# Perceiver layer on one core: other order of the cross-attention's value and probability matmuls, other owners of two copies, other PSUM banks, fewer dummy matmuls

**Trace summary.** One profiled execution on the slowest core, in us unless ns is written; L12 is line 12 of the kernel. 1 busy time (PEld: TensorE's weight loads), 2 busy tenths in 40 slices (PEclk: granted clock), 3 DMA queues, 4 the chain that ended last, 5 costly groups with the idle time before them and its releaser, 6 DMA issues.

```text
span 68.4 us, 1153 instructions
## 1 busy us (share of the span) xinstructions
PE 59.2 (87%) x374; PEld 47.6 (70%) x374; DVE 35.7 (52%) x132; ACT 24.9 (36%) x65; POOL 10.3 (15%) x42
## 2 busy tenths in 40 slices
PE   5998689989599959999798989999999999969700
PEld 1255637967444629996596559999999999958500
DVE  1006699469999898979987760011123011411620
ACT  0615176598116526220316634542350532400000
POOL 5881640001434000000006600000000000000000
PEclk9999999999999999999999999999999999999999
DMA  0799799999730000000000000000000000000032
GB/s 0 236 345 336 206 316 415 422 415 405 302 113 0 0 0 0 0 0 0 0 0 0 5 0 10 0 0 0 0 0 0 0 0 0 0 10 0 0 89 79
DMA packets 3239, 6.33 MB, mean 93 GB/s; under 512 B 416, under 2 KB 1696, under 8 KB 3232
## 3 DMA queue, kind: packets, MB, share of 16 engines
q1 hardware_dynamic: 2800, 5.71, 23.3%
q10 hardware_dynamic: 432, 0.52, 2.1%
HBM read 5.97 MB, written 0.26 MB: 91 GB/s over the span
## 4 chain that ended last, share of the span: by engine, by line
PE 62%; DVE 16%; DMA 7%; issue 5%; ACT 2%; POOL 2%; SPq 1%; DVEq 0%; POOLq 0%
PE bank L924 14%; PE bank L911 14%; DMA x_sb<-in_x 7%; PE bank L810 4%; PE bank L805 4%; PE bank L936 4%; DVE pv L578 3%; PE bank L884 3%; PE bank L860 3%; PE bank L722 3%; PE bank L794 2%; PE bank L931 2%; PE bank L865 2%; POOL rstd L280 2%; DVE nscore L439 1%
## 5 line engine op out<-in xcount | busy, mean ns | idle before, releaser
L385 ACT ACTIVATE hid<-bank 128x336 f32<-128x336 f32 x16 | 7.2, 451 | 10.8 <-PE bank L911 9.8
L924 PE MATMUL bank<-hid,w_sb 128*128 128x168 f32 x64 | 10.5, 307 | 0.5 <-DVE yT L634 0.5
L911 PE MATMUL bank<-xg,w_sb 128*128 128x168 f32 x64 | 10.3, 307 | 0.3 <-DVE xg L629 0.3
L634 DVE COPY yT<-bank 128x168 f32<-128x168 f32 x8 | 2.7, 333 | 14.8 <-PE bank L924 14.8
L924 PEld LDWEIGHTS bank<-hid,w_sb 128*128 128x128 f32 x64 | 9.4, 190 | 0.7 <-issue 0.7
L911 PEld LDWEIGHTS bank<-xg,w_sb 128*128 128x128 f32 x64 | 9.4, 190 | 0.5 <-issue 0.5
L296 POOL TENSOR_TENSOR rstd<-mv,half 128x1 f32<-128x1 f32 x4 | 2.2, 551 | 15.3 <-DVE mv L495 15.3
L684 PE MATMUL bank<-const-float32-0.0 128*32 128x512 f32 (+1 forms) x6 | 3.7, 769 | 0.8 <-PEq L1024 0.8
L860 PE MATMUL bank<-ident,pv 128*128 128x128 f32 x32 | 4.2, 278 | 0.0
L860 PEld LDWEIGHTS bank<-ident,pv 128*128 128x128 f32 x32 | 3.8, 192 | 0.5 <-DVE pv L578 0.5
L316 ACT ACTIVATE prob<-nscore,nbias,nrstd 128x128 f32<-128x128 f32 x8 | 3.9, 488 | 0.4 <-DVE nbias L443 0.3
(11 more groups left out here) (122 smaller groups left out, 104.8 us busy)
## 6 DMA issues: line engine op xcount, KB each, us to landing
w_sb<-in_w SPq DMA_DIRECT2D x8, 512.0 KB, 11.4
row_sb<-in_rows SPq DMA_DIRECT2D x1, 384.0 KB, 7.1
ws_sb<-in_w_self SPq DMA_DIRECT2D x1, 320.0 KB, 4.7
ctx_sb<-in_ctxT SPq DMA_DIRECT2D x1, 256.0 KB, 3.1
xT_sb<-in_xT ACTq DMA_DIRECT2D x1, 256.0 KB, 4.3
x_sb<-in_x SPq DMA_DIRECT2D x1, 256.0 KB, 4.5
out<-acc SPq DMA_DIRECT2D x2, 128.0 KB, 2.6
wqk_sb<-in_w_qk ACTq DMA_DIRECT2D x1, 128.0 KB, 3.3
```

Source lines behind the costliest of these rows:

```text
L385: a.activation(hidr[:, e % 2, 2 * c:2 * c + 2], bank[HR_BANK[e % 2][c]][:, 0:2 * WIDE].rearrange("p (c n) -> p c n", c=2), ACT.Gelu).then_ ...
L634: v.tensor_copy(yT[:, :, e], bank[YT_BANK][:, 0:WIDE].rearrange("p (t n) -> p t n", n=CELL)).then_inc(s["yT_done"], 1)
L911: last = mm(bank[HR_BANK[e % 2][c // 2]][:, c % 2 * WIDE:(c % 2 + 1) * WIDE], w1_sb[:, e, c * 128:(c + 1) * 128], xg[:, e].rearrange("p t ...
L924: last = mm(bank[YT_BANK][:, 0:WIDE], w2_sb[:, e, c], hidr[:, e % 2, c], start=(c == 0), stop=(c == FC - 1))
```

**Timings so far.**

| what | value |
|---|---|
| time, median of 3 runs | 72.47 us (71.53 to 72.59) |
| time of the profiled execution | 72.31 us |
| its span in the trace | 68.4 us |
| PE busy | 59.2 us (87%), 374 matmuls |
| DVE busy | 35.7 us (52%) |
| ACT busy | 24.9 us (36%) |
| GpSimd busy | 10.3 us (15%) |
| granted TensorE clock | full speed in every slice |
| chain that ended last | PE 62%, DVE 16%, DMA 7%, issue 5%, ACT 2%, GpSimd 2% |

**Reference program.**

```python
x = x + xattn(layernorm(x), ctx, ctx)   # 2 heads of 64, causal mask, softmax, Wp, bp
x = x + attn(layernorm(x))              # w_tor, in_proj (q, k, v), 16 heads of 8, attention over the
                                        # 4 slices, plus a toroidal bias, out_w
x = x + ffn(layernorm(x))               # 8 experts 128->512->128, GELU, top 2 per token, weighted, bias
# ffn: xs = xf[tokens sorted by expert]; h = gelu(ragged_dot(xs, w1)); ys = ragged_dot(h, w2) * weight
#      out = zeros.at[tok].add(ys)
```

**Modification.**

- PE's order in the cross-attention: `values(0)` comes ahead of `scores(3)`; it no longer waits for the rank's readers but for the first query copy. The matmul for `wqkv` moves from ahead of `values(0)` to behind `probs_out(0)`. The wait for the rank's readers goes to `probs_out(0)`, whose bank the rank now shares.
- ACT copies both halves of the values (the second was DVE's); `probs_by_key(0)` comes ahead of `values_out(0)`, and the copy of `wqkv` behind `both(3)` and `probs_by_key(2)`.
- DVE no longer makes `take` of slice 1 ahead of the residual loop; slices 1 and 2 are made in its last pass and slice 3 behind it.
- The banks of rank, bqkv, the xo outputs, xnT and qkv(3) are redistributed.
- ACT's third copy of `takeT` comes behind the first exponential of the self-attention.
- Two of the four dummy matmuls between the gathers are left out.
- The last expert's output goes to bank 1 in place of bank 7, and so does not wait for the copy of the expert before.

```diff
@@ -50,16 +50,16 @@
     WQC_BANK = 0
     KEY_BANK = [1, 2]
     QUERY_BANK = [3, 4]
-    RANK_BANK = 4
+    RANK_BANK = 0
     SCORE_BANK = [[5, 6], [1, 2], [5, 6], [1, 2]]
     PROBT_BANK = [5, 6, 1, 2]
     FOLD_BANK = [0, 7]
     VP_BANK = [3, 4]
-    XO_BANK = [0, 7, 3, 4]
+    XO_BANK = [0, 3, 5, 4]
     WQKV_BANK = 7
-    BQKV_BANK = 3
-    XNT1_BANK = [1, 5, 1, 5]
-    QKV_BANK = [6, 2, 0, 7]
+    BQKV_BANK = 4
+    XNT1_BANK = [1, 7, 1, 7]
+    QKV_BANK = [6, 2, 0, 3]
     X2_BANK = [3, 4]
     WARM_BANK = 2
     TURN_BANK = [1, 5, 1]
@@ -69,7 +69,7 @@
     GATHER_BANK = [0, 1, 5, 6]
     GATHER_REST = 7
     HR_BANK = [[0, 1], [5, 6]]
-    YT_BANK = 7
+    YT_BANK = [7] * 7 + [1]
     YS_BANK = [[2, 2], [2, 2], [2, 0]]
 
     XNT2_BANK = [0, 3, 4, 6]
@@ -335,14 +335,15 @@
                 a.activation(fold_sb[:, h], bank[FOLD_BANK[h]][:, 0:D], ACT.Copy).then_inc(s["fold_done"], 1)
             both(0)
             both(1)
+            probs_by_key(0)
             values_out(0)
-            probs_by_key(0)
             both(2)
             probs_by_key(1)
+            values_out(1)
+            both(3)
+            probs_by_key(2)
             act.wait_ge(s["wqkv_ps"], 1)
             a.activation(wqkv_sb[:].rearrange("p a d -> p (a d)"), bank[WQKV_BANK][:, 0:3 * D], ACT.Copy).then_inc(s["wqkv_done"], 1)
-            both(3)
-            probs_by_key(2)
             probs_by_key(3)
 
             def turned(k):
@@ -363,8 +364,9 @@
                     .then_inc(s["qkv_done"], 1)
             turned(0)
             turned(1)
-            turned(2)
             for i in range(2):
+                if i == 1:
+                    turned(2)
                 act.wait_ge(s["scd_done"], i + 1)
                 part = slice(0, 3) if i == 0 else slice(3, S)
                 a.activation(expd[:, part].rearrange("p q k h -> p (q k h)"), scd[:, part].rearrange("p q k h -> p (q k h)"), ACT.Exp, scale=QSCALE).then_inc(s["expd_done"], 1)
@@ -467,10 +469,6 @@
             v.tensor_scalar(code[:], code0[:], CODE, None, ALU.add).then_inc(s["code_done"], 1)
 
             slots_taken(0)
-            dve.wait_ge(s["vp_ps"], 2)
-            v.tensor_copy(vp_sb[:, 2:S].rearrange("p s h d -> p (s h d)"), bank[VP_BANK[1]][:]).then_inc(s["vp_late"], 1)
-            slots_taken(1)
-
 
             def row_sums(t):
                 dve.wait_ge(s["exp_done"], XH * (t + 1))
@@ -534,10 +532,11 @@
                     dve.wait_ge(s["x1_done"], w + 1)
                     norm_stats(1, x1[:, w], w)
                 if w == S:
+                    slots_taken(1)
                     slots_taken(2)
-                    slots_taken(3)
                 if w:
                     norm_apply(1, x1[:, w - 1], w - 1)
+            slots_taken(3)
             products(0, 1, 0, 2)
             products(1, 2, 0, 2)
             head_sums(0, 1, 0, 2, 1)
@@ -631,7 +630,7 @@
 
                 def by_feature(e):
                     dve.wait_ge(s["yT_ps"], e + 1)
-                    v.tensor_copy(yT[:, :, e], bank[YT_BANK][:, 0:WIDE].rearrange("p (t n) -> p t n", n=CELL)).then_inc(s["yT_done"], 1)
+                    v.tensor_copy(yT[:, :, e], bank[YT_BANK[e]][:, 0:WIDE].rearrange("p (t n) -> p t n", n=CELL)).then_inc(s["yT_done"], 1)
 
                 def gated(k, t0, t1):
                     if k >= 2:
@@ -713,8 +712,7 @@
                 if VP_BANK[i] == BQKV_BANK:
                     pe.wait_ge(s["bias_done"], 1)
                 else:
-                    pe.wait_ge(s["most_done"], 1)
-                    pe.wait_ge(s["code_done"], 1)
+                    pe.wait_ge(s["query_done"], 1)
                 pe.wait_ge(s["rows_in"], 16)
                 pe.wait_ge(s["ident_done"], 1)
                 for t in (2 * i, 2 * i + 1):
@@ -738,13 +736,10 @@
             scores(2)
             pe.wait_ge(s["picked_done"], 1)
             pe.wait_ge(s["tri_done"], 1)
+            pe.wait_ge(s["fold_done"], XH)
             mm(bank[RANK_BANK][:, 0:S * E], tri_b[:], picked[:].rearrange("p t e -> p (t e)"), start=True, stop=True)
             mm(bank[RANK_BANK][:, S * E:2 * S * E], ones_b[:], picked[:].rearrange("p t e -> p (t e)"), start=True, stop=True)\
                 .then_inc(s["rank_ps"], 1)
-            scores(3)
-            pe.wait_ge(s["fold_done"], XH)
-            mm(bank[WQKV_BANK][:, 0:3 * D], ws_sb[:, 0], ws_sb[:, 1:4].rearrange("p a d -> p (a d)"), start=True, stop=True).then_inc(s["wqkv_ps"], 1)
-            pe.wait_ge(s["ident_done"], 1)
 
             def probs_turned(t):
                 pe.wait_ge(s["score_done"], XH * (3 if t < 2 else 4))
@@ -755,20 +750,21 @@
 
             def probs_out(t):
                 pe.wait_ge(s["probT_done"], t + 1)
-                pe.wait_ge(s["vp_done"], 1)
-                if t == 1:
-                    pe.wait_ge(s["wqkv_done"], 1)
-                elif t >= 2:
-                    pe.wait_ge(s["vp_late"], 1)
+                pe.wait_ge(s["vp_done"], t // 2 + 1)
+                if t == 0:
+                    pe.wait_ge(s["most_done"], 1)
+                    pe.wait_ge(s["code_done"], 1)
                 for h in range(XH):
                     last = mm(bank[XO_BANK[t]][:, h * D:(h + 1) * D], probT[:, t, h], vp_sb[:, t, h], start=True, stop=True)
                 last.then_inc(s["xo_ps"], 1)
 
             values(0)
+            scores(3)
             probs_turned(0)
             values(1)
             probs_turned(1)
             probs_out(0)
+            mm(bank[WQKV_BANK][:, 0:3 * D], ws_sb[:, 0], ws_sb[:, 1:4].rearrange("p a d -> p (a d)"), start=True, stop=True).then_inc(s["wqkv_ps"], 1)
             probs_turned(2)
             probs_out(1)
             probs_turned(3)
@@ -776,6 +772,8 @@
 
             def transpose_1(t):
                 pe.wait_ge(s["xn_done"], t + 1)
+                if t == 1:
+                    pe.wait_ge(s["wqkv_done"], 1)
                 tr(bank[XNT1_BANK[t]][:, 0:B], xn[1][:, t], ident[:]).then_inc(s["xnT_ps"], 1)
 
             def chunk(t, k):
@@ -891,7 +889,7 @@
 
             for t in range(S):
                 gather(t)
-                if t < S - 2:
+                if t == 0:
                     keep_warm(GATHER_WARM)
             pe.wait_ge(s["most_done"], 1)
             fullest = pe.alloc_register("fullest_for_pe")
@@ -916,12 +914,12 @@
                 def expert_out(e):
                     pe.wait_ge(w2_in[e // 2], 16)
                     pe.wait_ge(s["hr_done"], 2 * (e + 1))
-                    if e:
+                    if e == 0:
+                        pe.wait_ge(s["xg_act"], 3)
+                    elif YT_BANK[e] == YT_BANK[e - 1]:
                         pe.wait_ge(s["yT_done"], e)
-                    else:
-                        pe.wait_ge(s["xg_act"], 3)
                     for c in range(FC):
-                        last = mm(bank[YT_BANK][:, 0:WIDE], w2_sb[:, e, c], hidr[:, e % 2, c], start=(c == 0), stop=(c == FC - 1))
+                        last = mm(bank[YT_BANK[e]][:, 0:WIDE], w2_sb[:, e, c], hidr[:, e % 2, c], start=(c == 0), stop=(c == FC - 1))
                     last.then_inc(s["yT_ps"], 1)
 
                 def by_slot(k, t):
```

More of the change, by code:

```diff
@@ L193, in perceiver_layer @@
         rstd_done idx_done mask_zeroed mask_done slot_done tor_zeroed tor_done pick_done pickw_done
-        gate_done      qkv_done expr_done x2b_done fold_done vp_ps vp_done vp_late
+        gate_done      qkv_done expr_done x2b_done fold_done vp_ps vp_done
         score_done exp_done probT_ps probT_done wqkv_ps wqkv_done bqkv_ps bqkv_done turn_ps turn_done xnT_ps xnT_done
```

**Estimate beforehand.** Limits alternate: PE's order, DVE's residual loop and self-attention, then PE from the gathers on. Terms 0.85 + 0.35 + 0.4 + 0.5 = 2.1 us, less 0.2 us for new waits, about 1.9 us: 70.6 us, range 69.8 to 71.7.

**Effect.** Change in run time: -3.8%.

| | before | after |
|---|---|---|
| time, median (lowest to highest) | 72.41 us (71.53 to 72.59) | 69.58 us (69.47 to 69.67) |
| ratio, 95% interval | | 0.9623 [0.9551, 0.9694] |
| span of the profiled execution | 68.4 us | 66.2 us |
| its time less its span | 72.31 - 68.36 = 3.95 us | 69.67 - 66.18 = 3.49 us |
| PE's records: matmuls, weight loads and separate waits | 808 | 806 |

What follows compares the result with a forecast made beforehand.

Steps and rivals of the forecast that it cites:

- The values first on PE: Cross-attention: values ahead of the wqkv matmul start the residual loop's regular rhythm about 1.0 us earlier; front 0.85 us gained.
- a slot matrix behind the loop: Behind DVE's residual loop: the 0.44 us matrix fills a 0.32 us wait for qkv and costs about 0.15 us beyond.
- The extra copy on ACT: Cross-attention: ACT takes another copy of 0.6 us, becomes nearly tight; granted as free.
- The exponential ahead of the third takeT copy: Self-attention: DVE idled 0.35 us for ACT's exponential behind the takeT copy; 0.35 us gained, on the path.
- Two dummies fewer between the gathers: Gathers: two dummy matmuls of 0.43 us together lie on the chain and go; taken as 0.4 us gained.
- The normed slices arrive in time: Gathers: normed slices hold nothing up once the dummies go, so 0.4 us of their 0.43 us is taken.
- The last expert's wait: End: the last expert waited for the copy at 60.12 us; 0.5 us with its latency, all on the path.
- 0.2 us were held back for new waits in ACT's order: ACT's tight order: an allowance of 0.2 us for new waits, taken off the 2.1 us sum.
- The granted clock stays full: Whole kernel: the granted clock was expected to stay full; no time was given to it.
- thinner PE work ahead of the experts: First two experts: lost clock, with some 1.1 us lost in front, would end near 74 us; slower by over 2%: 0.04.

Runs made afterwards that it cites:

- the front of the changed kernel alone: Changed kernel with gather dummies, last expert's bank and third takeT copy put back as before; only cross-attention order, banks and slot matrices differ: 69.51 us against 72.73 us.
- all the rest alone: Kernel before with only two gather dummies fewer, last expert in bank 1 and third takeT copy behind the first exponential: 70.58 us, ratio 0.9712.

**Why the prediction was right in direction and missed its range.**

The kernel went from 72.41 to 69.58 us, 2.83 us, where 1.9 us were forecast (70.6 us, at best 69.8). The main cause is the shorter schedule, which is 2.3 us of it: the last output copy, a point that both timelines share, came 2.28 us earlier, and the profiled span fell from 68.4 to 66.2 us. Some 0.5 us came from the time outside the span, 3.95 us in the profiled execution before and 3.49 us after, for which the prediction had no term. Of the schedule the largest part, 0.82 us by the first product of the self-attention (1.0 us with the starts levelled), is the cross-attention; with the front of the changed kernel alone the span fell by 0.85 us, with all the rest alone by 1.45 us.

Point by point:

- **The values first on PE bring the residual loop 1.0 us forward, less 0.15 us for a slot matrix behind the loop.** Right in sum, in part by luck. The first residual went from 15.45 to 14.43 us. PE's first output ended at 14.31 us where 13.9 us were forecast, the second at 15.62 us where 15.6 us were forecast. The 0.15 us for the matrix did not show: it ended where qkv arrived, and with it moved back DVE idled 0.32 us at that place. But the loop itself gave back 0.2 us of its lead, 1.02, 0.94 and 0.84 us at its first three residuals, which no step had. The extra copy on ACT was free, as forecast.
- **PE's order or DVE's lighter load?** In the changed kernel PE's order sets the first residual: DVE waited 0.54 us for PE ahead of it. The slot matrix is not what gained: the kernel before with only the slot matrices moved took 72.73 us, the same as the kernel before beside it, its second residual at 16.72 us where it had been at 16.67 us; and with the matrix put back ahead of the changed kernel's loop the first residual followed PE's first output by 0.12 us, as without it. The other part of DVE's relief, its 0.69 us copy of the second half of the values, was not tried alone. In the kernel before, PE's first output ended at 14.86 us, so a DVE with nothing else to do could have begun near 14.98 us. By this estimate 0.55 us of the 1.02 us need PE's order, and the rest may be owed to the copy.
- **The exponential ahead of the third takeT copy gives back 0.35 us.** Right mechanism, 0.47 us by the timelines: the wait closed, and DVE's sum could start at 28.19 us, before the instruction ahead of it had ended (27.52 + 0.75 = 28.27 us).
- **Two dummies fewer between the gathers give 0.4 us.** Too high, 0.23 us. "The normed slices arrive in time" was the step that failed: PE's weight loader waited 0.42 us for the last slice, for which DVE had itself waited 0.31 us for GpSimd's 1/sqrt. With the dummies back, the stretch from the reciprocal to the first xg copy took 10.14 us against 9.91 us. The trace of the kernel before had it: there the last slice was ready at 39.61 us, and PE reached the gathers that read it at 39.52 us.
- **The last expert's wait is worth 0.5 us.** Too low, 0.75 us. The idle time was 0.5 us, and the term was read from it alone. But the eight matmuls behind the wait took 1.38 us, where the eight of an expert took 1.14 us in a running sequence: the 0.24 us more went with the wait. With only this bank changed in the kernel before, sixteen matmuls took 2.45 us in place of 3.20 us.
- **0.2 us were held back for new waits in ACT's order.** None came up there.
- **The granted clock stays full, and thinner PE work ahead of the experts might cost clock in the first two of them.** It cost nothing: the first sixteen matmuls of the experts took 2.52 us and eight of a later one 1.14 us, both before and after, and the granted clock fell only behind PE's last matmul.
- **The 4 us outside the span had no term, so they were taken as fixed.** This is the step that put the time outside the range: without the 0.5 us the schedule's 2.3 us would have given about 70.1 us, inside. The time outside goes with the length of PE's instruction list. It is 3.35 us with 804 records, 3.5 to 3.6 us with 806, 3.7 to 4.0 us with 808, and 1.75 to 1.84 us with 810 and 812, in eleven kernels. The change takes out two dummy matmuls (four records) and adds two waits, 808 to 806. The step from 808 to 810 is shown best by the smallest edit: one dummy matmul of 64 columns added to the kernel before took it from 72.39 to 70.31 us with the span unchanged (68.6 and 68.55 us), and two of them in the changed kernel gave 68.08 us, with 1.84 us outside. The difference between 806 and 808 is less sure than that step, for the kernel before itself had 3.69 us in one comparison and 4.0 us in two others, and no kernel changed the list by two records downwards alone. So that the 0.5 us of this change come from the list is likely and not shown.

So leaving out the two dummy matmuls saved 0.23 us of the schedule, and by shortening PE's list kept the kernel 1.7 us slower than it could be: with them back it took 67.91 us.

What the length of the list does outside the span is open. The span ends with the last record, and no record of an engine lies behind it. The page counts DMA packets of kind "instruction"; in the changed kernel:

```profile
q8 instruction: 5, 0.08, 0.5%
q14 instruction: 3, 0.02, 0.1%
```

In the traces a packet of the first queue is 16 KB and one of the second 8 KB. All eleven traces have five of the 16 KB packets. The last of them starts between 0.13 us ahead of the span's end and 0.39 us behind it, and takes 0.9 to 1.4 us. So instructions are still being loaded while the program ends, but this happens in kernels with 4.0 us outside and with 1.8 us alike, and does not tell them apart.

The Trainium skill, page "Runtime: NRT & Kernel Launch", section "Instruction fetch mechanics", says that engines refill their instruction memory in blocks of 16 KiB (256 instructions), that crossing a boundary is mostly hidden, and that a taken branch to a block that is not loaded stalls until it is fetched. The five packets of 16 KB agree with the block size, those of 8 KB are half of it. A place of the program's end relative to such a boundary would fit a step of some 2 us between 808 and 810 records, which is then not hidden; that this is the mechanism no run here shows.

**What to carry to other kernels.**

Price a removed wait by the distance from the end of the piece before it to the end of the piece behind it, against the same pieces in a running sequence, and not by the idle time alone (0.50 us of idle time was worth 0.75 us, 0.35 us was worth 0.47 us). Before a filler or a dummy on an engine is priced, ask what that engine would wait for next: here about half of the 0.43 us that the dummies took turned into a wait for the normed slice. And look at the time less the span of every version: if it moves while the schedule doesn't, try one or two small instructions more on the longest list before judging an edit, since a good reordering and a bad list length can hide each other.

**What the runs showed of the hardware that was not expected.**

- The time outside the recorded span is steady for one kernel (1.74 to 1.82 us, 1.71 to 1.78 us, 3.29 to 3.61 us) and differs by up to 2.3 us between kernels that do the same work. It fell from 3.69 to 1.77 us by one 64-column matmul.
- The clock at the start of an execution varies, and the page hides it. The four matmuls on the context took 1.03 us in the profiled execution before and 1.61 us in that after, by the rows below, and their weight loads 0.73 and 1.40 us. The page has the granted clock as full in both stretches, but the clock records of the two traces begin only 4.21 and 6.31 us after the start of the span, and what lies ahead of the first record counts as full. In the eleven traces the four matmuls took 1.03 us where the records begin at 3.6 to 4.8 us, 1.16 us where they begin at 5.4 us, and 1.5 to 1.8 us where they begin at 6.2 to 6.7 us. By these durations what PE did of them ahead of the records ran at the lower of the two levels, 1.2 GHz and not 2.4 GHz, though PE had run dummy matmuls since 0.82 us in both kernels. So the statement that the clock was full in every slice holds only from there on. This goes with the place of the first masked copy, 8.20 to 8.64 us in the eleven traces.

```profile
4.75 1.03 PE L693 MATMUL bank<-ctx_sb,wqk_sb 128*128 128x256 f32 x4
```

```profile
5.15 1.61 PE L692 MATMUL bank<-ctx_sb,wqk_sb 128*128 128x256 f32 x4
```
